# Shared expert of a two-layer block: two token chunks in the two halves of one bank, zero-padded down weights

## The chip, the cores and the metric

The kernel is one program on one core of a Trainium2 chip. The metric is device time in microseconds of that core. TensorE is called PE here, VectorE DVE, ScalarE ACT, GpSimd POOL and SyncE SP; SP issues nearly all DMAs.

## The reference, cut to what matters

Input x is (2, 1024, 128) in fp32, 2048 tokens. Two layers follow one another; each adds to x an attention part and a feed-forward part, both from a normalised x. The first has 16 heads with softmax and an FP4-quantised feed-forward. The second has a linear attention with 4 heads and a mixture of 160 experts (8 chosen per token) beside one shared expert:

```
xn = layernorm(x)
x  = x + attention_0(xn) + ffn_fp4(xn)
xn = layernorm(x)
routed = sum over 8 chosen experts: weight * (silu(xn @ w_gate[e].T) @ w_down[e].T)
shared = silu(xn @ w_gate_shared.T) @ w_down_shared.T      # 128 -> 64 -> 128
x  = x + linear_attention_1(xn) + routed + shared
```

The change touches `shared` only. Its hidden size INTER is 64, half of the 128 partitions.

## The kernel before, in words

Five engine programs run side by side and are held together by semaphores. The order of the work on each engine is written out by hand; each engine's queue is in order. The tokens are 16 tiles of 128 (NT), 4 groups of 4 tiles (GT, NG), or 4 chunks of 512 columns (CH).

*Setup, up to some 45 us.* PE transposes the loaded weights into bank 0 (lines 1624 to 1627); the last one, of the shared down weights `shd_raw` (128 x 64), signals `w2T_pe`. ACT waits for that and copies out `outT`, `rT`, `shgT` and `shdT` (lines 626 to 630), and goes on with `h_T(2)`, `h_T(3)` and the heads. PE's `qkv(2)` waits for `h_T(2)`. POOL begins with the identity matrix `ident`, before its memsets.

*First layer, up to some 330 us.* 171 exponentials of ACT (line 615) run beside PE's scores and values, with other work slotted in by a table of positions.

*The join, 330 to 392 us.* PE runs, in this order: routing products, ranks, `k_T`, `q_T`, `v_tiles`; `shared_gate(0)`, `shared_gate(1)`; transposes of the exponentiated keys (`exp_T`); `context`; `weights_T(0)` to `weights_T(5)`, the transposes of the first expert weights, one bank, each waiting for the eviction of the one before; `attn_shared(0)`; `shared_gate(2)`; `combine_T(2)`; `attn_shared(1)`; `shared_gate(3)`; `attn_shared(2)`; `attn_shared(3)`. `shared_gate(c)` multiplies chunk c of the normalised inputs XT by `shgT` into 64 partitions of bank 4 or 5 (line 1769). ACT's `shared(c)` applies silu from there into SHS (line 719). `attn_shared(g)` makes, for each of the four tiles of group g, two products that add into one place: queries times the mixed context (line 1780), and SHS times `shdT` (line 1781). DVE's `x2(g)` adds the bank to X. Behind `x2(3)` DVE runs `rows(1)`, the row numbers of the second half of the scatter, and then `weigh(0)`, the first expert tile.

ACT's order there is `exp_T`, `by_expert(0)`, `exp_k(1)`, `exp_T`, `shared(0)`, `shared(1)`, `weights(0)` to `weights(3)`, `by_expert(1)`, `weights(4)`, `weights(5)`, `shared(2)`, `by_expert(2)`, `shared(3)`. When `by_expert(2)` is done SP stores the table of combination weights to memory (lines 412, 413), waits for it, and loads it back in broadcast form, a pair of experts at a time (`load_combine`, line 394, tile CWB). POOL meanwhile scatters normalised rows into the expert inputs, 80 indirect DMAs (line 527), the first 40 behind `rows(0)`, the others behind `rows(1)`.

*The experts, 387 us to the end.* Six of the sixteen tiles of tokens (768 columns) go through all 80 pairs of experts, two tiles of 384 columns per pair (`gate` line 1869, `silu` line 774, `weigh` line 1315, `down` line 1875), 60 steps before and 100 after a middle part. In the middle part (482 to 580 us) the scattered rows of the other ten tiles come back as 40 blocks of expert inputs (line 398, tile `Hn` in the trace), are transposed (line 1907), and go through their experts. SP waits at step 49 for all scatters, then issues the first four of these loads. At the end POOL gathers results and DVE adds them.

Many tiles of the join live in the memory of the expert weights W, so the trace shows SHS, Q1, `mix` and others as W.

Of the kernel before, what the change touches and what calls it, by code (L numbers as in the profile page):

```python
# [4 lines left out]
F32 = mybir.dt.float32  # L5
# [5 lines left out]
ACT = mybir.ActivationFunctionType  # L11
AX = mybir.AxisListType

P = 128


def two_block_layer_kernel(
# [10 lines left out]
    CH = 512  # L28
# [20 lines left out]
    NE, INTER, _ = e_gate.shape  # L49
# [28 lines left out]
    with es:  # L78
        def sb(name, shape, dt, stack=es):
            return stack.enter_context(nc.sbuf_tensor(name, shape, dt))  # L80

        def sem(name):
            return es.enter_context(nc.semaphore(name))
# [4 lines left out]
        def bank(k):  # L88
            return PS[:, k, :]


        ident = sb("ident", [P, P], F32)
# [20 lines left out]
        shd_raw = sb("shd_raw", [P, INTER], F32)  # L113
        rT = sb("rT", [P, NE], F32)
        shgT = sb("shgT", [P, INTER], F32)
        shdT = sb("shdT", [INTER, P], F32)
        nb = sb("nb", [P, NT], F32)
        rank_own = sb("rank_own", [P, P], BF16)
        rank_all = sb("rank_all", [P, P], BF16)
# [64 lines left out]
        XT = sb("XT", [P, T], F32, ph1)  # L184
# [40 lines left out]
        def mid(n):  # L225
            taken[0] += n
            return Wf[:, taken[0] - n:taken[0]]
# [11 lines left out]
        SHS = mid(2 * CH).rearrange("p (c n) -> p c n", c=2)  # L239
# [26 lines left out]
        S = {n: sem(n) for n in names}  # L266
# [192 lines left out]
        def _(pool):  # L459

            nc.gpsimd.memset(ident[:, :], 0.0)
            pool.drain()
            nc.gpsimd.affine_select(out=ident[:, :], in_=ident[:, :], compare_op=ALU.not_equal, fill=1.0,
                                    base=0, pattern=[[-1, P]], channel_multiplier=1).then_inc(S["consts"], 1)
# [16 lines left out]
            for g in range(NG):  # L481
                pool.wait_ge(S["r1_dve"], g // CB + 1)
                for t in range(GT * g, GT * g + GT):
                    last = nc.gpsimd.tensor_scalar(XN[:, t, :], X[:, t, :], mv[:, t, 0:1], ir[:, 0, t:t + 1],
                                                   ALU.subtract, ALU.mult)
# [31 lines left out]
            for h in range(H1):  # L517
                r = slice(HD1 * h, HD1 * h + HD1)
                last = nc.gpsimd.memset(hmask[r, r], 1.0)
# [15 lines left out]
            for b in range(NBT):  # L535
# [4 lines left out]
                for j in range(QB):  # L540
                    at = pool.snap(mine[j], min_val=0, max_val=2 * P * (NP - 1))
                    last = nc.gpsimd.tensor_copy(WGb[:, b % 2, P * j:P * j + P], Wf[:, bass.ds(at, P)])  # L542
# [17 lines left out]
        def _(act):  # L560
            def copy(dst, src):
                return nc.scalar.activation(dst, src, ACT.Copy)  # L562
# [8 lines left out]
            def h_T(g):  # L571
                act.wait_ge(S["hT_pe"], g + 1)
                nc.scalar.activation(HT[:, CH * g:CH * g + CH], bank(2 + g % 2), ACT.Identity,
                                     bias=cols[:, 1:2], scale=cols[:, 0:1]).then_inc(S["hT_act"], 1)
# [52 lines left out]
            copy(outT[:, :], bank(1)[:, 0:D])  # L627
            copy(rT[:, :], bank(0)[:, 0:NE])
            copy(shgT[:, :], bank(0)[:, NE:NE + INTER])
            copy(shdT[:, :], bank(0)[0:INTER, 256:256 + P]).then_inc(S["w2T_act"], 1)  # L630
            h_T(2)
            h_T(3)
            heads(2)
# [57 lines left out]
            def by_expert(r):  # L691
                act.wait_ge(S["ct_pe"], r + 1)
                c = slice(2 * P * r, 2 * P * r + 2 * P)
                copy(CWT[:, 0, c], bank(7)[:, 0:2 * P])
                copy(CWT[0:NE2, 1, c], bank(7)[0:NE2, 2 * P:4 * P]).then_inc(S["ct_act"], 1)
# [16 lines left out]
                copy(EKt[:, GT * g:GT * g + GT, :], bank(k).rearrange("p (t n) -> p t n", t=GT))\  # L712
                    .then_inc(S["ekT_act"], 1)

            def shared(c):
                act.wait_ge(S["sh_pe"], c + 1)
                if c >= 2:
                    act.wait_ge(S["at_pe"], c - 1)
                nc.scalar.activation(SHS[0:INTER, c % 2, :], bank(4 + c % 2)[0:INTER, :], ACT.Silu)\
                    .then_inc(S["sh_act"], 1)  # L720

            def weights(n):
                act.wait_ge(S["wT2_pe"], n + 1)
                copy(W[:, 2 * n:2 * n + 2, :, :].rearrange("p a k n -> p (a k n)"), weight_bank(n))\
                    .then_inc(S["wev_act"], 1)
# [29 lines left out]
            exp_T(2, 0)  # L755
            exp_T(3, 1)
            shared(0)
            shared(1)
            weights(0)
            weights(1)  # L760
            weights(2)
# [1 line left out]
            by_expert(1)  # L763
            weights(4)
            weights(5)
            shared(2)
            by_expert(2)
            shared(3)

            def silu(g):  # L770
                act.wait_ge(S["g_pe"], g + 1)
# [665 lines left out]
        def _(pe):  # L1437
            MM, TR = nc.tensor.matmul, nc.tensor.transpose
# [4 lines left out]
            for a in range(3):  # L1443
                last = TR(bank(0)[:, P * a:P * a + P], qkvw_raw[:, a, :], ident[:, :])
            last.then_inc(S["wT_pe"], 1)

            def h_T(g):
                pe.wait_ge(S["h_dve"], g + 1)
                if g >= 2:
                    pe.wait_ge(S["hT_act"], g - 1)  # L1450
                for j in range(GT):
                    last = TR(bank(2 + g % 2)[:, P * j:P * j + P], Hn[:, GT * g + j, :], ident[:, :])
                last.then_inc(S["hT_pe"], 1)
# [170 lines left out]
            for a in range(2):  # L1624
                TR(bank(0)[:, 80 * a:80 * a + 80], rt_raw[:, a, :], ident[0:80, 0:80])
            TR(bank(0)[:, NE:NE + INTER], shg_raw[:, :], ident[0:INTER, 0:INTER])
            TR(bank(0)[0:INTER, 256:256 + P], shd_raw[:, :], ident[:, :]).then_inc(S["w2T_pe"], 1)
            h_T(2)
            h_T(3)
            qkv(2)  # L1630
# [88 lines left out]
            def combine_T(r):  # L1719
                if r == 0:  # L1720
                    pe.wait_ge(S["z_act"], NRS)
                else:
                    pe.wait_ge(S["ct_act"], r)
                pe.wait_ge(S["cp_dve"], r + 1)
                for t in range(2):
                    w = cw[:, r, t, :]
                    TR(bank(7)[:, P * t:P * t + P], w[:, 0:P], ident[:, :])
                    last = TR(bank(7)[0:NE2, P * (2 + t):P * (3 + t)], w[:, P:NE], ident[:, :])
                last.then_inc(S["ct_pe"], 1)
# [33 lines left out]
                pe.wait_ge(S["cx_dve"], b + 1)  # L1763
                MM(bank(b)[:, 0:P], ctxs[:, b, :], wo1[:, :], start=True, stop=True).then_inc(S["mix_pe"], 1)

            def shared_gate(c):
                if c >= 2:
                    pe.wait_ge(S["sh_act"], c - 1)
                MM(bank(4 + c % 2)[0:INTER, :], shgT[:, :], XT[:, CH * c:CH * c + CH],
                   start=True, stop=True).then_inc(S["sh_pe"], 1)  # L1770

            def attn_shared(g):
                if g >= 2:
                    pe.wait_ge(S["x2_dve"], g - 1)
                pe.wait_ge(S["mix_dve"], min(g + 1, B))
                pe.wait_ge(S["sh_act"], g + 1)
                for j in range(GT):
                    t = GT * g + j
                    o = bank(g % 2)[:, P * j:P * j + P]
                    MM(o, Q1[:, P * t:P * t + P], mix[:, t // NB, :], start=True, stop=False)  # L1780
                    last = MM(o, SHS[0:INTER, g % 2, P * j:P * j + P], shdT[:, :], start=False, stop=True)  # L1781
                last.then_inc(S["at_pe"], 1)

            def evicted(n):
# [45 lines left out]
            rank(4)  # L1830
            pe.wait_ge(S["pr_act"], NT // 2)
            shared_gate(0)
            shared_gate(1)
            pe.wait_ge(S["ek_act"], 1)
            exp_T(0, 0)
            exp_T(1, 1)
# [16 lines left out]
            mix_w(1)  # L1853
            weights_T(5)
            attn_shared(0)
            shared_gate(2)
            combine_T(2)
            attn_shared(1)
            shared_gate(3)
            attn_shared(2)  # L1860
            attn_shared(3)

# [108 lines left out]
            for c in range(DC):  # L1971
# [3 lines left out]
                for j in range(ND // DC):  # L1975
                    n = ND // DC * c + j
                    last = TR(bank(4 + c)[:, P * j:P * j + P], MT[:, P * n:P * n + P], ident[:, :])
# [32 lines left out]
```

## Time and profile before

| | us |
|---|---|
| runs of the kernel | 711.8, 712.5, 714.51 (median 712.5) |
| profiled execution, its own time | 716.39 |
| its span (first to last instruction) | 714.5 |
| PE busy | 663.1 (93%) |
| ACT busy | 469.5 (66%) |
| DVE busy | 463.1 (65%) |
| POOL busy | 228.1 (32%) |
| mean granted clock of PE | 0.982 of full |

The page follows one execution. Busy times are of instructions that compute; PEld is PE's weight load, which can lie beside a matmul. A row of a timeline reads: start, length of the group, engine, line, operation, output and inputs, shape (for PE rows x columns of the array, then partitions x elements of the moving tile), count, and in brackets the idle time before it and what ended it. An fp32 matmul is two PE instructions, an fp32 transpose one.

### The profile page before, as it was taken

To read this page: it belongs to the slowest core of one execution; us is meant where nothing else is said; L and a number is where in the kernel's file an instruction comes from. 1 tells how busy PE (TensorE), PEld (TensorE's weight loads), DVE (VectorE), ACT (ScalarE), POOL (GpSimd) and SP (SyncE) were. 2 spreads that over 40 slices of the span, in tenths; PEclk is the share of its full clock that TensorE was granted. 3 is DMA by queue.
4 is the path that set the end of the run, shared out by engine and by line. 5 is a ranking of instruction groups with operands and counts; after the bars stand their busy time and mean duration, and the time that the engine had idled before them with its cause. 6 is when DMAs were issued, how large, how long until landed. Compare 5 with 4: busy or idle time off the path is not lost.

```text
span 714.5 us, 12754 instructions
## 1 busy us (share of the span) xinstructions
PE 663.1 (93%) x4092; PEld 378.4 (53%) x4092; DVE 463.1 (65%) x1335; ACT 469.5 (66%) x665; POOL 228.1 (32%) x374
## 2 busy tenths in 40 slices
PE   5858899999999999799978999999999999999998
PEld 3512222222222222498755666668999975555554
DVE  7788867552855778557553676666565655666764
ACT  4759989899999999567551344446777753333332
POOL 1740000000000000000057777724444327777740
PEclk9969999999999999999999999999999999999999
DMA  8999920000000000001035899986777747887773
GB/s 240 380 301 277 345 81 1 1 1 1 2 1 0 1 2 0 1 1 61 1 92 168 262 281 272 290 255 191 218 224 222 224 147 202 203 207 204 205 188 104
DMA packets 81720, 104.68 MB, mean 147 GB/s; under 512 B 28982, under 2 KB 45654, under 8 KB 81654
## 3 DMA queue, kind: packets, MB, share of 16 engines
q1 hardware_dynamic: 76534, 93.36, 44.3%
q0 software_dynamic: 5120, 10.50, 5.3%
q8 instruction: 34, 0.56, 0.3%
q14 instruction: 32, 0.26, 0.1%
HBM read 70.83 MB, written 43.48 MB: 160 GB/s over the span
## 4 chain that ended last, share of the span: by engine, by line
PE 70%; DVE 12%; ACT 10%; issue 5%; DVEq 2%; POOL 0%; POOLq 0%; ACTq 0%
PE PS L1875 15%; PE PS L1869 14%; ACT E L615 8%; PE PS L1511 6%; PE PS L1926 5%; PE PS L1916 5%; PE PS L1907 3%; PE PS L1796 2%; PE PS L1497 2%; PE PS L1655 2%; PE PS L1560 2%; PE PS L1463 2%; PE PS L1585 1%; PE PS L1781 1%; PE PS L1780 1%
## 5 line engine op out<-in xcount | busy, mean ns | idle before, releaser
L615 ACT ACTIVATE E<-PS 128x1536 f32<-128x1536 f32 x171 | 233.8, 1522 | 15.6 <-PE PS L1497 15.1
L774 ACT ACTIVATE SI<-PS 128x384 f32<-128x384 f32 x160 | 78.4, 490 | 129.2 <-PE PS L1869 116.5
L1511 PE MATMUL PS<-E,VS 128*32 128x512 f32 x1024 | 137.1, 616 | 1.2 <-DVE OS L959 1.2
L1315 DVE TENSOR_TENSOR HM<-SI,CWB 128x384 f32<-128x384 f32 x160 | 88.8, 557 | 67.9 <-ACT SI L774 67.2
L1875 PE MATMUL PS<-HM,W 128*128 128x384 f32 x320 | 129.9, 490 | 2.5 <-DVE HM L1315 2.5
L1869 PE MATMUL PS<-XT,W 128*128 128x384 f32 x320 | 129.4, 489 | 0.0
L527 POOL DMA_INDIRECT expert_inputs<-XN,rows_i x80 | 81.0, 1012 | 57.2 <-DVE rows_i L1267 33.1
L1875 PEld LDWEIGHTS PS<-HM,W 128*128 128x128 f32 x320 | 61.0, 192 | 44.8 <-issue 3.7
L1497 PE MATMUL PS<-QT,KT 32*128 32x512 f16 x512 | 66.8, 388 | 12.0 <-ACT E L615 10.5
L1497 PEld LDWEIGHTS PS<-QT,KT 32*128 32x128 f16 x512 | 16.5, 91 | 114.1 <-ACT E L615 96.0
L1869 PEld LDWEIGHTS PS<-XT,W 128*128 128x128 f32 x320 | 58.1, 191 | 32.8 <-issue 0.3
L472 POOL COPY VS<-V 128x256 f32<-128x256 f32 x8 | 4.3, 545 | 206.9 <-PE PS L1511 188.9
L1380 DVE SCALAR_TENSOR_TENSOR hTb<-at_slot,even_to,PS 128x128 f32<-128x128 f32 x160 | 44.9, 344 | 38.4 <-ACT PS L793 38.4
L542 POOL COPY XT<-W 128x128 f32 x160 | 40.9, 299 | 67.1 <-PE PS L1916 53.6
L1926 PE MATMUL PS<-W,hTb 128*128 x320 | 43.8, 280 | 0.3 <-DVE hTb L1380 0.3
L1916 PE MATMUL PS<-HT,XT 128*128 128x128 f32 x320 | 42.3, 275 | 0.0
L1511 PEld LDWEIGHTS PS<-E,VS 128*32 128x32 f32 x1024 | 21.6, 109 | 35.7 <-issue 35.5
L1926 PEld LDWEIGHTS PS<-W,hTb 128*128 128x128 f32 x320 | 38.8, 191 | 1.3 <-issue 1.3
L1916 PEld LDWEIGHTS PS<-HT,XT 128*128 128x128 f32 x320 | 39.0, 192 | 0.3
L553 POOL DMA_INDIRECT XN<-expert_outputs,rows_i x32 | 31.4, 980 | 20.3 <-DMA expert_outputs<-w_raw 10.8
L562 ACT ACTIVATE W<-PS 128x512 f32<-128x512 f32 (+2 forms) x41 | 22.3, 563 | 20.2 <-PE PS L1796 13.8
L553 POOL DMA_INDIRECT Hn<-expert_outputs,rows_i x32 | 31.5, 985 | 9.8 <-issue 9.8
(296 smaller groups left out, 960.9 us busy)
## 6 DMA issues: line engine op xcount, KB each, us to landing
CWB<-combine_weights SPq DMA_DIRECT2D x160, 192.0 KB, 3.8
expert_inputs<-zeros SPq DMA_DIRECT2D x8, 1280.0 KB, 14.3
w_raw<-expert_weights SPq DMA_DIRECT2D x40, 256.0 KB, 4.5
Hn<-expert_inputs SPq DMA_DIRECT2D x40, 256.0 KB, 3.0
expert_outputs<-w_raw SPq DMA_DIRECT2D x40, 256.0 KB, 3.3
expert_weights<-in_L_ffn_w_gate_dram SPq DMA_DIRECT2D x4, 1280.0 KB, 9.4
expert_weights<-in_L_ffn_w_down_dram SPq DMA_DIRECT2D x8, 640.0 KB, 8.6
expert_outputs<-zeros SPq DMA_DIRECT2D x1, 5120.0 KB, 18.0
```

The source lines that it names most:

```text
L527: pool.indirect_dma_start(out=xs_dram, out_offset=bass.IndirectOffsetOnAxis(ap=rows_i[:, t, k:k + 1], axis=0), in_=XN[:, TS0 + t, :], in_o ...
L553: pool.indirect_dma_start(out=YG[t % YSLOTS][:, k, :], out_offset=None, in_=y_dram, in_offset=bass.IndirectOffsetOnAxis(ap=rows_i[:, t, k: ...
L615: nc.scalar.activation(E[:, g % RING, 0:w, :], PS[:, 3 * (g % 2):3 * (g % 2) + w, :], ACT.Exp, scale=SCALE0).then_inc(S["exp_act"], 1)
L774: nc.scalar.activation(SI[:, g % 2, :], gate_bank(g)[:, 0:DW], ACT.Silu).then_inc(S["s_act"], 1)
L1315: TT(HM[:, g % 4, :], SI[:, g % 2, :], CWB[:, w % 4, DW * c:DW * c + DW], ALU.mult)\
L1380: last = STT(hTb[:, b % 2, P * j:P * j + P], at_slot[:, :], even_to[:, n:n + 1], bank(2 + b % 2)[:, P * j:P * j + P], ALU.is_lt, ALU.mult)
L1497: last = MM(bank(3 * (g % 2) + u % 3), KT[r, n, P * k:P * k + P], QT[r, n, CH * c:CH * c + CH], start=True, stop=True)
L1511: last = MM(PS[32 * c:32 * c + 32, 6, :], VS[:, s, k, c, :], E[:, u // 3 % RING, u % 3, :], start=(k == 0), stop=(k == NB - 1), skip_group ...
L1869: MM(gate_bank(g)[:, 0:DW], W[:, w, 0, :], XT[:, DW * c:DW * c + DW], start=True, stop=True)\
L1875: MM(bank(c)[:, 0:DW], W[:, w, 1, :], HM[:, g % 4, :], start=(w == 0), stop=(w == NP - 1), skip_group_check=True).then_inc(S["d_pe"], 1)
L1916: last = MM(bank(2 + b % 2)[:, P * j:P * j + P], WGb[:, b % 2, P * j:P * j + P], xsT[:, b % 2, P * j:P * j + P], start=True, stop=True)
L1926: last = MM(bank(4 + b % 2)[:, P * j:P * j + P], hTb[:, b % 2, P * j:P * j + P], Wd[:, bass.ds(at[j], P)], start=True, stop=True)
```

## The change

The gate products of chunks 0 and 1 go into partitions 0 to 63 and 64 to 127 of bank 4, those of chunks 2 and 3 likewise into bank 5. One silu over 128 partitions serves each pair. SHS then holds a pair of chunks, one above the other, and the product with the down weights reads all 128 partitions; the down weights are held twice, with zeros in the half that belongs to the other chunk. For this the weights are transposed a second time into partitions 64 to 127, and the tile is zeroed at the start. `shared_gate(1)` (chunks 2 and 3) stands where `shared_gate(2)` stood, `shared_gate(3)` is gone, and on ACT `shared(1)` stands where `shared(2)` stood.

```diff
-        shdT = sb("shdT", [INTER, P], F32)
+        shdT = sb("shdT", [P, 2, P], F32)
...
             nc.gpsimd.memset(ident[:, :], 0.0)
+            nc.gpsimd.memset(shdT[:, :, :], 0.0)
             pool.drain()
...
-            copy(shdT[:, :], bank(0)[0:INTER, 256:256 + P]).then_inc(S["w2T_act"], 1)
+            copy(shdT[0:INTER, 0, :], bank(0)[0:INTER, 256:256 + P])
+            copy(shdT[INTER:P, 1, :], bank(0)[INTER:P, 256 + P:256 + 2 * P]).then_inc(S["w2T_act"], 1)
...
-            def shared(c):
-                act.wait_ge(S["sh_pe"], c + 1)
-                if c >= 2:
-                    act.wait_ge(S["at_pe"], c - 1)
-                nc.scalar.activation(SHS[0:INTER, c % 2, :], bank(4 + c % 2)[0:INTER, :], ACT.Silu)\
-                    .then_inc(S["sh_act"], 1)
+            def shared(i):
+                act.wait_ge(S["sh_pe"], i + 1)
+                nc.scalar.activation(SHS[:, i, :], bank(4 + i), ACT.Silu).then_inc(S["sh_act"], 1)
...
             shared(0)
-            shared(1)
             weights(0)
...
-            shared(2)
+            shared(1)
             by_expert(2)
-            shared(3)
...
-            TR(bank(0)[0:INTER, 256:256 + P], shd_raw[:, :], ident[:, :]).then_inc(S["w2T_pe"], 1)
+            TR(bank(0)[0:INTER, 256:256 + P], shd_raw[:, :], ident[:, :])
+            MM(bank(0)[INTER:P, 256 + P:256 + 2 * P], shd_raw[:, :], ident[:, :], start=True, stop=True)\
+              .then_inc(S["w2T_pe"], 1)
...
-            def shared_gate(c):
-                if c >= 2:
-                    pe.wait_ge(S["sh_act"], c - 1)
-                MM(bank(4 + c % 2)[0:INTER, :], shgT[:, :], XT[:, CH * c:CH * c + CH],
-                   start=True, stop=True).then_inc(S["sh_pe"], 1)
+            def shared_gate(i):
+                for h in range(2):
+                    c = 2 * i + h
+                    last = MM(bank(4 + i)[INTER * h:INTER * h + INTER, :], shgT[:, :], XT[:, CH * c:CH * c + CH],
+                              start=True, stop=True)
+                last.then_inc(S["sh_pe"], 1)
...
-                pe.wait_ge(S["sh_act"], g + 1)
+                pe.wait_ge(S["sh_act"], g // 2 + 1)
...
-                    last = MM(o, SHS[0:INTER, g % 2, P * j:P * j + P], shdT[:, :], start=False, stop=True)
+                    last = MM(o, SHS[:, g // 2, P * j:P * j + P], shdT[:, g % 2, :], start=False, stop=True)
...
             shared_gate(0)
-            shared_gate(1)
...
             attn_shared(0)
-            shared_gate(2)
+            shared_gate(1)
             combine_T(2)
             attn_shared(1)
-            shared_gate(3)
             attn_shared(2)
```

## Rows read from the trace of the kernel before

**Rows 1.** The page: busy time by engine; costliest groups, with mean ns of one.

```profile
PE 663.1 (93%) x4092; PEld 378.4 (53%) x4092; DVE 463.1 (65%) x1335; ACT 469.5 (66%) x665; POOL 228.1 (32%) x374
...
L615 ACT ACTIVATE E<-PS 128x1536 f32<-128x1536 f32 x171 | 233.8, 1522 | 15.6 <-PE PS L1497 15.1
```

**Rows 2.** Windows of PE: stretch, length, busy (instructions touching it), clock, DMA share, GB/s.

```profile
354.39:356.26 1.87, 1.87 (x7) 1.00 0.00 0
366.34:368.12 1.78, 1.78 (x18) 1.00 0.79 200
...
374.60:375.61 1.01, 1.01 (x4) 1.00 0.08 28
376.10:379.33 3.23, 3.23 (x18) 1.00 0.55 184
...
380.33:387.00 6.67, 6.67 (x34) 1.00 0.76 213
389.85:392.39 2.54, 0.00 (x1) 0.96 0.15 52
```

**Rows 3.** The chain of waits, 354 to 397 us: start, length, engine, tile, line.

```profile
362.77 1.07 ACT W L719 x2
...
387.11 0.69 DVE X L1272
...
391.68 0.57 DVE HM L1315
```

**Rows 4.** Who waited for whom, PE, 482 us to the end: total, times, longest.

```profile
PE PS L1907 <- issue: 2.2, 7, 0.4
```

**Rows 5.** The timeline of PE inside the first group of `attn_shared`.

```profile
372.10 0.49 PE L1780 MATMUL PS<-W 128*128 128x128 f32 x2
372.52 0.48 PE L1781 MATMUL PS<-shdT,W 64*128 64x128 f32 x2
```

**Rows 6.** The timeline of PE in the attention stage, one step of four value products.

```profile
102.27 1.06 PE L1511 MATMUL PS<-E,VS 128*32 128x512 f32 x8
```

**Rows 7.** Window at that step's start: length, PE busy, PEld busy, clock, DMA.

```profile
102.27:102.40 0.13, 0.13 (x4) 0.13 (x8) 1.00 0.00 0
```

**Rows 8.** The timeline of DVE at the start, and of ACT and PE near 22 us.

```profile
3.86 1.63 DVE L829 BATCH_NORM_STATS2 stats<-X 128x6 f32<-128x128 f32 x8
...
22.33 0.29 ACT L562 ACTIVATE shdT<-PS 64x128 f32<-64x128 f32 x1
22.48 1.45 ACT L573 ACTIVATE HT<-PS,cols 128x512 f32<-128x512 f32 x2
...
23.32 0.59 PE L1463 MATMUL PS<-qkvT,HT 128*128 128x384 f32 x1 [0.62 <-ACT HT L573]
```

**Rows 9.** The timeline of ACT, SP's queue and PE: combination weights and expert inputs.

```profile
376.30 0.64 ACT L562 ACTIVATE W<-PS 128x256 f32<-128x256 f32 x2
380.58 12.60 SPq L394 DMA_DIRECT2D CWB<-combine_weights  x9
...
472.49 2.09 SPq L398 DMA_DIRECT2D Hn<-expert_inputs  x4
...
482.76 0.60 PE L1907 MATMUL PS<-ident,Hn 128*128 128x128 f32 x4
```

**Rows 10.** The tile CWB, 376 to 388 us: its eight loads.

```profile
DMA to landing us min/median/max: 4.6/5.0/5.1
```

**Rows 11.** Line 527, POOL's scatters: durations in ns, first and last start.

```profile
L527 POOL DMA_INDIRECT expert_inputs<-XN,rows_i x80: 954/959/1617, 362.4 to 466.3; - x80
```

**Rows 12.** DMA view, 469 to 470 and 472 to 475 us: scatter packets; loads' landing.

```profile
q0 software_dynamic: 26, 0.05, 12.5%
...
Hn<-expert_inputs SPq DMA_DIRECT2D x4, 256.0 KB, 4.7
```

**Rows 13.** Window after PE's pause: PE, PEld, DVE, ACT, POOL busy, clock, DMA.

```profile
392.30:395.00 2.70, 2.61 (x4) 1.50 (x5) 1.43 (x3) 0.96 (x2) 2.14 (x2) 0.50 0.34 125
```

## The prediction
> **What bounds the kernel now.** I read the page's busy shares first, then the chain of waits between 354 and 397 us, then PE's busy time in windows cut at its own instruction starts, and last the rows of ACT, DVE, SP and POOL around that stretch. The page gives PE 93% of the span [rows 1]. The edits sit in two places: four small instructions near 22 us, ahead of the attention stage, and the shared expert between 354 and 387 us, the join between the first layer and the experts. In that join PE is busy without a gap up to 387.00 [rows 2]. Then DVE adds the last group to X (387.11) and runs `rows(1)`, and only at 391.68 multiplies the first expert tile. PE meanwhile has run four gates and stands idle for 2.54 us [rows 2, 3]. So whatever PE saves before 387.00 moves everything behind it, if nothing else is late. From 482 us to the end PE waits 2.7 us in all, of which the largest entry is 2.2 us put down to issue [rows 4]: that part simply slides with its start.
>
> The stretch is made of these blocks [rows 2]. The second group of `attn_shared` (16 PE instructions, as each fp32 matmul is two) takes 3.23 us, and the first, from 371.37, as long; the last two groups together 6.67. A gate product of one chunk takes 1.01, with one more of that length at 379.33; the two at 354.39 together 1.87. `context(1)`, 16 instructions of the same 128-column size, takes only 1.78, which is 0.111 an instruction against 0.208 in the last two groups. (The counts are of instructions that touch the window, so they hold up to two neighbours.) The difference is the shape: `attn_shared` alternates between 128\*128 and 64\*128 matmuls, and each pair then starts 0.42 after the one before, with the size of the work unchanged [rows 5]; `context` keeps 128\*128 throughout.
>
> **The change, part by part.** All terms are differences to the profiled execution, 716.39 us (span 714.5).
>
> 1. *One tile shape in `attn_shared`.* The second product now reads all 128 partitions of SHS against a weight tile half of which is zeros, so all 64 instructions are 128\*128. At `context`'s rate a group costs 16 x 0.111 = 1.78 us. Groups 0 and 1 save 3.23 - 1.78 = 1.45 each, groups 2 and 3 save 6.67 - 3.56 = 3.11: together -6.0. Bounds: nothing (the rate has another cause, 0.208 stays) and -6.0. I take -6.0, since it is the rate of the nearest row, with stationary and moving tiles of the same size and all sums going into one place. As to the rule: the Trainium skill, page "TensorEngine Tiling (Array Packing)", section "Key Properties", says that a change of tiling mode drains the engine. The trace agrees, with 0.208 against 0.111 us an instruction; with no such rule this term would be 0, and with it it is -6.0.
>
> 2. *Gate products in column halves.* Two chunks go to partitions 0-63 and 64-127 of one bank. No 64-column pair stands in the trace; the nearest row is L1511, four products of 32 columns. Its eight instructions take 1.06 us, and four of them are in flight within the first 0.13 us [rows 6, 7], where eight such instructions one after another at a chunk's half of 0.5 us would take 4. So the column groups run beside each other. By that, two chunks cost about what one does: 1.01. By the serial end they cost 1.87, as now. At 354.39 that is a gain of 0.86, or 0. Later, one chunk at 374.60 becomes two (0 by the one, a loss of 0.86 by the other), and the chunk at 379.33 goes, -1.00. I take the concurrent end: -0.86 and -1.00, so -1.86 in all. The serial end is -0.14 in all.
>
>  A rule that speaks against it: the Trainium skill, "TensorE: Matmul & The Clock Gate", section "Step-by-step: what each phase is for", says that matmuls themselves stay in program order and only weight loads are pulled ahead. By it the second chunk's first half would wait for the first chunk's second half, and the pair would take about three halves, some 1.5 us. By this rule the whole term would be about -0.9. The L1511 row, with four in flight at once out of products that are also pairs, speaks for the full overlap.
>
>  The first of these gains lies on the path. ACT copies the transposed keys right behind PE there, then loads the silu table, runs the silus and evicts the first weights, and PE's weight transposes wait for each eviction. DVE's parts there (`context`, `choose(1)`, `choose(2)`) start from PE's results and move along.
>
> 3. *One silu for two chunks.* The two 64x512 silus take 1.07, spaced 0.48 [rows 3]. One over 128 partitions has the same 512 elements in each. The nearest 128x512 activations, `h_T`, take 1.45 for two [rows 8], so 0.67 apart. The saving is 0.48 (same cost as 64 partitions) down to 0.29; I take 0.48, as the length of an activation goes by elements per partition. It is on the path (between table load and first eviction). The later silu costs nothing: it runs while PE goes through group 1, and `attn_shared(2)` needs it only after that.
>
> 4. *Front.* PE gets one more product (two instructions) before `w2T_pe`, in another column mode than its neighbours; ACT gets one more copy. ACT's queue holds `h_T(2)` and `h_T(3)` behind these copies, and PE's `qkv(2)` waits for them (0.62 idle, [rows 8]); the heads, their square roots, DVE's splitting and the attention stage follow in a chain. The copy costs 0.16 (the spacing of `shdT` to `HT`). PE's product makes ACT wait, as the copies now start within 0.1 us of the transpose's end: 0.2 to 0.7. Sum 0.2 (if ACT's wait is absorbed) to 0.9; I take +0.5, near the middle. The memset of 128x256 on POOL costs nothing: it delays `ident` by some 0.3 us, and DVE, the first to use it, goes on only when X lands at 3.86 [rows 8]. If that cover were gone it would cost 0.3.
>
> 5. *What is late next.* (a) The weights of the combination. `by_expert(2)` stands behind the silu on ACT (the block at 376.30), then SP stores the table, waits, and issues loads from 380.58 [rows 9]; the first two land 4.6 to 5.1 us after their issues, the second issued half a microsecond later, about 386 [rows 10], and `weigh(0)` needs them. The chain moves earlier by 0.86 + 0.48 + 1.45 = 2.8 only, so to 383.2. DVE is ready for `weigh(0)` at 391.68 - 8.3 = 383.4. A tie; I price it 0 to 0.5, taking 0. (b) The scatter. POOL's 80 indirect DMAs start at 362.4 behind `rows(0)`, which this change doesn't touch, and follow one another to 466.3; their last packets are in the window 469:470 [rows 11, 12]. SP reached its wait for them at 472.49, too late to wait [rows 9]. It now reaches it at 464.2 and stands until about 469.5-470.5. The loads land a median of 4.7 later [rows 12], 474.2 to 475.2; PE wants the first at 482.76 - 8.3 = 474.5 [rows 9]. Behind the wait in SP's queue are only these loads and combination weights from pair 30 on, not needed before the second expert run. I take +0.3, bounds 0 and 1.8.
>
> Sum: -6.0 - 1.86 - 0.48 + 0.5 + 0 + 0.3 = -7.5. Profiled execution: 716.39 - 7.5 = 708.9. It was 3.9 above the median of the runs; the saving is in instructions, so it carries over whole: 712.5 - 7.5 = **705.0 us**.
>
> **Rivals.**
> - *The mode drain stays.* If PE's slow rate comes from the alternation of banks of weights or operands and not of shapes, term 1 is 0: -1.5, 711.0. For it: the product after the change still alternates two sources. Against it, [rows 5] beside [rows 2]: same columns, same size, half the rate.
> - *Column halves overlap in part.* The queue of PE takes instructions in order, so the first chunk's second half, which needs the same columns, holds back the second chunk: three halves of 0.5, 1.5 a pair instead of 1.01. Each of the two pairs costs 0.5 more, term 2 is -0.9, the sum -6.5: 706.0. The page named in term 2 states this order.
> - *Column halves don't overlap.* Term 2 is -0.14: the sum is -5.8, 706.7. For both: no 64-wide pair in the trace. Against both: [rows 6, 7].
> - *The transfers take it back.* Combination weights or scattered rows land 2 to 3 us late, with the DMA engines busy (share 0.76 in the window from 380.33, [rows 2]). A longer pause of PE has a second price: after the 2.54 us pause PE ran at a granted clock of 0.50, the 1.2 GHz level, for the whole window 392.30 to 395.00 [rows 13], which costs half of 2.7 us; a second such stretch would cost 1.4 more. Together 2 to 4 us: 707 to 709, say 708.
> - *Slower.* The front delay is paid not once but again and again. Attention is 171 exponentials whose turn lasts 1.37 us (233.8 / 171, [rows 1]), with DVE and PE side jobs slotted between them; a side job that comes late by its wait costs a turn. Six missed turns (8.2 us) cancel the gain, from there on it is a loss; with eight it is 712.5 - 7.5 + 11 = 716. Against it: everything in that stage starts from the same delayed heads, so the slots keep their distances.
>
> **How the numbers follow.** Forecast 0.62, own range 703.6 to 706.5; halves overlap in part 0.07, not at all 0.06; transfers 0.13; drain stays 0.08; slower 0.04. A measurement here tells 0.5% (3.6 us) from no change. 706.0, 706.7 and 708 are on the faster side (708.9 is the edge); the drain case is within it. Faster 0.87, same 0.10, slower 0.03. Range 703.0 to 708.8: it leaves out the drain case, the slower one, and part of the transfers.
>
> **What would show it.** In the profile after: `attn_shared` groups of about 1.8 us with only 128\*128 shapes; L1769's successor with four instructions in about 1 us, not 1.9; one silu of 128x512 ahead of the first weights; `weigh(0)` near 384 and the PE pause before it again about 2.5 us; L1463 of `qkv(2)` near 23.8 instead of 23.32. Wrong would be: groups still above 3 us, a pause above 3.5 us at the first `down`, or PE waiting for the expert inputs near 475.

## The result and the profile after

The kernel after is faster: 707.3 us against 715.5 us, medians of eight runs each, ratio 0.988 with a 95% interval of 0.985 to 0.992. The kernel before took 711.8 to 718.0 in these eight runs, where the three at hand for the prediction had a median of 712.5. The forecast, 705.0 on that median, is a ratio of 0.9895; as a time it is 2.3 us low, and as a difference it is 7.5 us where the medians differ by 8.2. The profiled execution has a span of 707.0 us against 714.5, 7.5 less; the forecast sum was 7.5.

The page's first rows, of the kernel after. PE's busy time falls by 5.8 us against [rows 1], and ACT has one instruction less.

```profile
span 707.0 us, 12756 instructions
...
PE 657.3 (93%) x4094; PEld 376.2 (53%) x4094; DVE 462.4 (65%) x1335; ACT 468.7 (66%) x664; POOL 228.4 (32%) x375
```

The windows of PE in the kernel after: stretch, length, busy time (instructions touching it), granted clock, DMA share, GB/s. They answer to [rows 2].

```profile
355.78:356.80 1.02, 1.02 (x7) 1.00 0.00 0
355.90:356.20 0.30, 0.30 (x2) 1.00 0.00 0
371.45:373.33 1.88, 1.88 (x19) 1.00 0.19 65
373.33:374.34 1.01, 1.01 (x6) 1.00 0.03 8
374.83:376.62 1.79, 1.79 (x19) 1.00 0.20 66
376.62:380.19 3.57, 3.57 (x34) 1.00 0.53 183
382.94:385.67 2.73, 0.01 (x1) 1.00 0.91 275
```

The pair of gate products takes 1.02 us where the two chunks took 1.87, and in its middle two instructions are in flight at once. The groups of `attn_shared` take 1.88, 1.79 and, for the last two, 3.57, where they took 3.23, 3.23 and 6.67. The pause ahead of the first `down` is 2.73 us, as it was 2.54. From the first gate product to the first gate of the experts it was 387.00 - 354.39 = 32.61 us and is 380.19 - 355.78 = 24.41: the join is 8.2 us shorter.

The timeline of PE inside a group shows the cause of the rate; it answers to [rows 5]. Both products now have one shape, and a pair starts 0.22 after the one before, not 0.42.

```profile
371.89 0.39 PE L1780 MATMUL PS<-W 128*128 128x128 f32 x2
372.12 0.39 PE L1781 MATMUL PS<-shdT,W 128*128 128x128 f32 x2
```

The chain of waits between 354 and 390 us in the kernel after holds one silu behind the table load and then the first weights' eviction, where [rows 3] had two silus in 1.07:

```profile
362.02 1.28 ACT L719
363.31 0.60 ACT W L719
363.91 0.50 ACT W L563
```

The front has become longer. This is the timeline of ACT and PE near 22 us; it answers to [rows 8]. ACT now waits 0.22 for the added product, copies twice into `shdT`, and PE's `qkv(2)` waits 0.88 instead of 0.62.

```profile
22.07 0.28 ACT L563 ACTIVATE V<-PS 128x128 f32<-128x128 f32 x1
22.11 0.43 PE L1625 MATMUL PS<-ident,shd_raw 128*64 128x128 f32 x2
22.58 0.28 ACT L563 ACTIVATE outT<-PS 128x128 f32<-128x128 f32 x1 [0.22 <-PE PS L1625]
...
23.04 0.56 ACT L563 ACTIVATE shdT<-PS 64x128 f32<-64x128 f32 x2
23.62 1.44 ACT L574 ACTIVATE HT<-PS,cols 128x512 f32<-128x512 f32 x2
...
24.45 0.59 PE L1460 MATMUL PS<-qkvT,HT 128*128 128x384 f32 x1 [0.88 <-ACT HT L574]
```

From the V copy ahead of the block to `qkv(2)` it is 24.45 - 22.07 = 2.38 us. Before it was 23.32 - 21.73 = 1.59 (a V copy starts at 21.73 there). The front thus costs 0.8 us. The 0.34 us by which the V copy itself is later is no part of it: in the profiles of all kernels here that copy starts anywhere from 21.7 to 22.9, with or without the edits at the front.

The books of the profiled execution close as follows, each as later (+) or earlier (-) than before: +0.34 ahead of the edits, +0.78 front, +0.27 attention stage, -8.20 join, +0.09 pause, +0.10 up to the first expert inputs (482.76, now 476.14), -0.94 from there to the end of the last `down`. The sum is -7.56. Neither the attention stage nor the middle part holds an edit; the experiments show how far both scatter.

### The profile page after: what moved, and what is told of

It reads as the page before. It is cut to its first block, busy times and chain, and to the rows that moved or that the text cites. A ratio compares the mean times of both kernels' runs of the same rounds, so it can differ in the third digit from the quotient of the medians.

```text
span 707.0 us, 12756 instructions
## 1 busy us (share of the span) xinstructions
PE 657.3 (93%) x4094; PEld 376.2 (53%) x4094; DVE 462.4 (65%) x1335; ACT 468.7 (66%) x664; POOL 228.4 (32%) x375
## 4 chain that ended last, share of the span: by engine, by line
PE 71%; DVE 12%; ACT 10%; issue 5%; DVEq 1%; POOL 0%; POOLq 0%; ACTq 0%
PE PS L1873 15%; PE PS L1867 14%; ACT E L616 8%; PE PS L1508 7%; PE PS L1924 5%; PE PS L1914 5%; PE PS L1494 3%; PE PS L1905 3%; PE PS L1796 3%; PE PS L1557 2%; PE PS L1654 2%; PE PS L1460 2%; PE PS L1582 1%; PE PS L1462 1%; DVE qy L881 1%
## 5 line engine op out<-in xcount | busy, mean ns | idle before, releaser
L1508 PEld LDWEIGHTS PS<-E,VS 128*32 128x32 f32 x1024 | 21.7, 110 | 36.7 <-issue 36.5
```

What stands on the lines that cost most here:

```text
L1508: last = MM(PS[32 * c:32 * c + 32, 6, :], VS[:, s, k, c, :], E[:, u // 3 % RING, u % 3, :], start=(k == 0), stop=(k == NB - 1), skip_group ...
```

## The experiments

In each profile I measure the same distances: *front*, from the last V copy ahead of `h_T(2)` to `qkv(2)`; *join*, from the first `attn_shared` to the experts' first gate (15.63 us before, 8.74 after); and *pause*, PE's idle time ahead of the first `down`. They repeat far better than whole times, whose ratios carry 0.3 to 0.6% either way. Each time stands beside the median of the kernel before in runs made along with it on the same chip; that is why this median is 714.0, 714.2 or 714.6. Lines left out of an edit are marked by `...`.

**1. The padding alone.** The kernel before, with zeros in the upper halves of SHS and of the weights; gate products and silus as before.

```diff
+            nc.gpsimd.memset(shdT[:, :], 0.0)
...
+            nc.gpsimd.memset(SHS[INTER:P, :, :], 0.0)
...
-                    last = MM(o, SHS[0:INTER, g % 2, P * j:P * j + P], shdT[:, :], start=False, stop=True)
+                    last = MM(o, SHS[:, g % 2, P * j:P * j + P], shdT[:, :], start=False, stop=True)
```

> The kernel before with only the zero padding: the products with the down weights read all 128 partitions (upper halves of SHS and of the down weights set to zero), gate products and silus stay one chunk each in partitions 0 to 63, no second copy of the weights. Theory (the drain at a change of tile shape is the main term): groups of attn_shared of 1.8 us instead of 3.23 and 3.33, PE's gates of the experts start about 6.0 us earlier, ratio to before about 0.9915. Rival (the slow rate is due to the alternation of two sources): groups stay at 3.2 to 3.3 us, no difference. The halves of a bank, if they carry the gain: no difference either.

Measured: 709.35 us against 714.0, ratio 0.993 (0.990 to 0.995). The join takes 9.93 us, 5.7 less. The windows of PE over the first, the second, and the last two groups:

```profile
372.74:374.54 1.80, 1.80 (x18) 1.00 0.11 36
376.11:377.90 1.79, 1.79 (x18) 1.00 0.20 66
379.00:382.67 3.67, 3.67 (x33) 1.00 0.41 103
```

The rate belongs to the tile shape; two sources still alternate and cost nothing. This part alone brings 5.7 of the 8.2 us.

**2. All but the padding.** The kernel after, whose second product reads only the 64 partitions of its chunk.

```diff
-                    last = MM(o, SHS[:, g // 2, P * j:P * j + P], shdT[:, g % 2, :], start=False, stop=True)
+                    r = slice(INTER * (g % 2), INTER * (g % 2) + INTER)
+                    last = MM(o, SHS[r, g // 2, P * j:P * j + P], shdT[r, 0, :], start=False, stop=True)
```

> The kernel after without the zero padding: the second product reads only the 64 partitions that hold its chunk, against weights in the same partitions; column halves, one silu and second copy of the weights stay. Theory: groups of attn_shared back at 3.2 to 3.3 us, so the time is 6 us above the kernel after, and against before -1.86 (halves) - 0.48 (silu) + 0.8 (front) = -1.5 us, ratio 0.998. Rival (halves carry the gain): as fast as the kernel after, 0.988.

Measured: 712.8 against 714.0, ratio 1.000 (0.997 to 1.0025). The join is 14.64 us, 1.0 below before: the gate product that is gone, and no more. The groups are slow again:

```profile
369.62:372.86 3.24, 3.24 (x19) 1.00 0.18 61
377.69:384.26 6.57, 6.57 (x33) 1.00 0.53 167
```

**3. Another order, no zeros.** The kernel before, with the four 128-row products of a group first and then the four 64-row ones. In this run every product of the first four carried the start flag, and three of four tiles lost the queries' part of their sum.

```diff
-                    MM(o, Q1[...], mix[...], start=True, stop=False)
-                    last = MM(o, SHS[...], shdT[:, :], start=False, stop=True)
+                    MM(bank(g % 2)[:, P * j:P * j + P], Q1[...], mix[...],
+                       start=True, stop=True, skip_group_check=True)
+                for j in range(GT):
+                    last = MM(bank(g % 2)[:, P * j:P * j + P], SHS[...], shdT[:, :],
+                              start=False, stop=True, skip_group_check=True)
```

> The kernel before with only the order inside attn_shared changed: first the four products of 128 rows, then the four of 64 rows, so two changes of shape a group instead of eight. Same work, no zeros. Theory (a price per change of shape, (3.33 - 1.79) / 8 = 0.19 us each): a group costs 1.79 + 2 x 0.19 = 2.2 us, 4 x 1.1 = 4.5 us saved, ratio 0.994. Rival (64-row products are slow themselves, about 0.3 us instead of 0.22 whatever their neighbours): groups stay above 2.9 us, at most 1.5 us saved.

Measured: 708.7 against 714.0, ratio 0.992 (0.990 to 0.995), join 10.99 us, 4.6 less. The timeline of PE, first group:

```profile
370.89 1.06 PE L1779 MATMUL PS<-W 128*128 128x128 f32 x8
371.88 1.16 PE L1782 MATMUL PS<-shdT,W 64*128 64x128 f32 x8
372.96 1.07 PE L1769 MATMUL PS<-XT,shgT 128*64 128x512 f32 x2
```

Eight instructions of 64 rows fit into 1.08 us, start to start with the next line, just as eight of 128 rows into 0.99. So 64-row products are not slow; changes of shape are. In this group the instructions start 0.11 us apart on either side of the change, and the two gaps at the change are 0.205 and 0.213: the price of one change is spread over two gaps, 0.09 and 0.10 us more. A group costs 3.33 us with eight changes and 1.79 with none, which is 0.19 a change, and 2.1 to 2.2 with two.

**4. The same order with one start flag to a bank.** The edit is against run 3.

```diff
-                       start=True, stop=True, skip_group_check=True)
+                       start=(j == 0), stop=True, skip_group_check=True)
```

> The grouped order of attn_shared once more (the kernel before, four products of 128 rows, then four of 64), with the start flag on the first product of a bank alone, so that the later ones write into columns not yet written and each second product adds to its first. Same instructions and same expected time as the grouped order before: groups of about 2.1 us, 4.6 us saved, ratio 0.993. Rival for the time (the flag matters to the rate): groups of another length than in that run.

Measured: 707.6 against 714.6, ratio 0.991 (0.989 to 0.994), join 10.99 us again; this one adds up all tiles. Windows of its first and last group:

```profile
369.28:371.40 2.12, 2.12 (x19) 1.00 0.18 62
378.10:380.27 2.17, 2.17 (x18) 1.00 0.35 131
```

**5. The front left out.** The kernel after without the second transposition and its copy.

```diff
-            MM(bank(0)[INTER:P, 256 + P:256 + 2 * P], shd_raw[:, :], ident[:, :], start=True, stop=True)
...
-            copy(shdT[INTER:P, 1, :], bank(0)[INTER:P, 256 + P:256 + 2 * P])
```

> The kernel after without the second transposition of the down weights and its copy near 22 us (the second chunk of each pair thus gets no shared expert). Theory: the front costs 0.8 us (qkv(2) started 1.13 us later than before, of which 0.35 lay ahead of the edits), and it carries through to the end: qkv(2)'s first product about 0.8 us earlier in its distance to the V copy ahead of the weights' copies, and the time 0.8 us below the kernel after. Rival: attention takes the delay up, the join starts at the same distance as in the kernel after, 0.

Measured: 707.5 against 714.0, ratio 0.991 (0.987 to 0.995), which can't tell 0.8 us. The distance can: the front is 1.60 us again, and the join 8.74.

```profile
22.19 0.28 ACT L563 ACTIVATE V<-PS 128x128 f32<-128x128 f32 x1
...
23.79 0.91 PE L1459 MATMUL PS<-qkvT,HT 128*128 128x384 f32 x2 [0.62 <-ACT HT L574]
```

Does it carry through attention? To the first exponential all of it does: that starts 16.64 or 16.65 us behind the V copy in the five profiles with the front of the kernel after (after, runs 2, 7, 8, 10), and 15.85 to 15.88 in the five with the short front (before, runs 1, 3, 4, 5). Further on less is certain. From the V copy to the last exponential there are 268.4, 268.4 and 268.1 us in the three profiles with the front of the kernel after and, inside attention, the same long stretch at half clock and no other (runs 2, 7, 8), against 267.7 and 267.6 with the short front (runs 3, 5). By these 0.6 of the 0.8 us arrive. But run 1, with the short front and one such long stretch too, takes 268.7; there the stretch begins 1.1 us behind the first exponential, and in runs 3 and 5 within 0.1 of it. That the place of the stretch makes the difference is not shown, so how much of the 0.8 us reaches the join stays open.

**6. The small weights off the path.** The kernel after, with the transposes behind `h_T(3)` on PE and the copies ahead of the first exponential on ACT. The edit in outline, PE's order on the left and ACT's on the right:

```diff
 # PE                                # ACT
+            h_T(2)                  -            (wait for w2T_pe, five copies)
+            h_T(3)                               h_T(2)
             (transposes)                         ...
-            h_T(2)                               head_roots(3)
-            h_T(3)                  +            (wait for w2T_pe, five copies)
```

> The kernel after with the small weights' block off the front's path: PE transposes them behind h_T(3), where it waits for ACT anyway, and ACT copies them out behind head_roots(3), ahead of its first exponential, where it then stands idle for 4.5 us. Theory (front delay carries through): qkv(2) starts 0.78 + 0.60 = 1.4 us earlier in its distance to the V copy before it, and so does the join; the time is 1.4 us below the kernel after. Rival (DVE's chain of head splitting or the later copies take it back): qkv(2) earlier, the first first_heads_T not, 0.

Measured: 705.2 against 714.2, ratio 0.987 (0.981 to 0.9925). The front is 1.27 us, 1.1 shorter than after and 0.3 shorter than before, and the last exponential comes 267.4 us after the V copy, 0.9 us earlier than in runs 2, 7 and 8. The first exponential is only 0.2 us earlier (16.44 behind the V copy), as the copies now stand ahead of it. The theory's 1.4 was too high by what PE's `qkv(2)` waits for `h_T(2)` anyway:

```profile
21.96 0.28 ACT L563 ACTIVATE V<-PS 128x128 f32<-128x128 f32 x1
22.12 1.46 ACT L574 ACTIVATE HT<-PS,cols 128x512 f32<-128x512 f32 x2
...
23.23 0.91 PE L1460 MATMUL PS<-qkvT,HT 128*128 128x384 f32 x2
```

**7. rows(1) earlier.** The kernel after, with DVE's `rows(1)` behind `x2(0)`.

```diff
-            for g in range(NG):
+            x2(0)
+            rows(1)
+            for g in range(1, NG):
                 x2(g)
-            rows(1)
```

> The kernel after with DVE's rows(1) moved from behind x2(3) to behind x2(0). Theory (the combination weights land in a tie with rows(1)): attn_shared(3) waits 0.5 us for x2(1); weigh(0) is then bound by the landing of CWB, 0.4 to 0.5 us earlier than in the kernel after, so PE's pause ahead of the first down stays about 2 us and the time falls by at most 0.5 us. Rival (the loads have slack): weigh(0) starts 3 us earlier, right behind x2(3), and PE's pause falls below 0.5 us.

Measured: 704.6 against 714.2, ratio 0.987 (0.982 to 0.993). `weigh(0)` starts 3.06 us behind the first gate instead of 4.78, and is now bound by the combination weights. The timeline of DVE:

```profile
382.03 1.10 DVE L1313 TENSOR_TENSOR HM<-SI,CWB 128x384 f32<-128x384 f32 x2 [2.17 <-DMA CWB<-combine_weights]
```

Both expectations miss: the weights had 1.3 us of slack behind the 0.45 that the join lost, more than the tie's 0.5 and less than 3. In this run they landed 8.0 us after the store began (374.02 to 382.03). In the kernel after the same 8.0 from 375.69 give 383.7, when DVE came to `weigh(0)` at 384.97.

**8. And the combination first.** The same, with `combine_T(2)` and `by_expert(2)` ahead of the second pair and its silu.

```diff
             attn_shared(0)
+            combine_T(2)
             shared_gate(1)
-            combine_T(2)
...
+            by_expert(2)
             shared(1)
-            by_expert(2)
```

> The same, and combine_T(2) and by_expert(2) ahead of the second pair of gate products and its silu, which lie on the path of the combination weights. Theory: by_expert(2) ends 1.6 us earlier, CWB lands 1.6 us earlier, and weigh(0) follows it: 2.0 us below the kernel after, PE's pause near 1 us. Rival (slack): nothing beyond the run with rows(1) early.

Measured: 703.1 against 714.2, ratio 0.985 (0.979 to 0.990). `weigh(0)` starts 1.9 us behind the first gate, and the pause is gone: the first `down` follows the fourth gate. So the chain of the combination weights is real and bound the pause in run 7. But PE now waits further on. The waits of PE between 466 and 700 us:

```profile
PE PS L1906 <- DMA Hn<-expert_inputs: 1.2, 1, 1.2
```

**9. All three moves.** Runs 6, 7 and 8 together.

> The kernel after with all three moves: small weights later, rows(1) behind x2(0), combine_T(2) and by_expert(2) first. Theory: 1.4 + 2.0 = 3.4 us below the kernel after, ratio to before 0.984; with the shorter pause possibly no stretch at half clock behind the first down, which would give 1.5 more. Rival (scatters bind once the join is this early: SP already waits 4.7 us for them): PE waits for the expert inputs at its first inputs_T, and about 2 of the 3.4 us are lost there.

Measured: 702.7 against 714.2, ratio 0.9845 (0.980 to 0.989), the lowest median, though not apart from run 8. Front 1.27, pause none. PE waits 1.2 us for the expert inputs, and SP stands 7.0 us for the scatter, 4.7 in the kernel after:

```profile
SPq L398 <- DMA expert_inputs<-XN,rows_i: 7.0, 1, 7.0
```

**10 and 11. The kernel after and all three moves, side by side on one chip.**

> The kernel after, unchanged, on the chip of the next run, for its ratio to before and for its distance to it. Expected 0.988 to 0.990, join (first attn_shared to the experts' first gate) 8.74 us.

> The kernel with all three moves, unchanged, beside the kernel after: 1.0 (front, as carried through in the profiles) + 2.9 (pause ahead of the first down) + 0 to 1.6 (no stretch at half clock there) - 1.2 (expert inputs) = 2.7 to 4.3 us below it. Rival (the gain of the earlier join is handed back to the scatter): under 1.5 us.

Measured: 705.9 us (ratio 0.989, 0.9865 to 0.992) for the kernel after and 704.4 us (0.986, 0.9825 to 0.989) for the three moves. The join of the kernel after is 8.75 us again. The distance of 1.5 us is less than the 2.7 expected, the intervals overlap, and the two profiles have equal spans (702.1 and 702.0). Up to the first `down` the second is 1.3 us ahead: the front and the attention stage give 0.5 and the pause 2.9, but a stretch at half clock costs 1.6 between the first gate product and `attn_shared(0)`, and the join with `rows(1)` inside is 0.45 longer. (Run 10 has such a stretch at 296.1, where it costs nothing: from the last exponential to the first gate product both take 61.51 us.) From that `down` to the first expert inputs the second gains another 1.5, as it has no stretch at half clock there. From those inputs to the last `down` it loses 2.6, of which at most 1.9 are waits for late inputs; the rest is not explained:

```profile
PE PS L1906 <- DMA Hn<-expert_inputs: 1.9, 2, 1.7
```

So a version with all three moves may be the better one, by 1.5 to 3 us by the medians. The runs don't separate it from the kernel after, and part of its gain does go to the scatter.

## Why the prediction came out as it did

- *One tile shape: right in cause, 6.0 forecast, 5.9 measured* (1.35, 1.44 and 3.10 in the groups). Group 0 keeps 0.1 for the change of shape into the gate product. Run 1 excludes the rival that the sources' alternation makes it slow; runs 3 and 4 show that it is the change of shape and not the 64 rows. The Trainium skill's rule ("TensorEngine Tiling (Array Packing)", "Key Properties"), that changing the tiling mode drains the engine, agrees with 0.19 us for each change here.
- *Column halves: right.* 1.85 measured, 1.86 forecast. The pair costs 1.02 us, against 1.01 for one chunk, so neither rival stands. The four instructions start in two pairs, 7 ns apart inside a pair and 0.48 us from pair to pair. The Trainium skill ("TensorE: Matmul & The Clock Gate", "Step-by-step: what each phase is for") says that matmuls stay in program order. The forecast's rival read this so that the second chunk's first half waits for the first chunk's second half, which would make 1.5 us; the trace excludes that reading. Whether program order itself was kept it can't tell, as its rows don't name the chunk.
- *One silu: right.* 0.49 us from silu to eviction, where two took 0.97; 0.48 was forecast.
- *Front: the step that was mis-sized.* 0.5 forecast, 0.78 measured, within the bounds of 0.2 and 0.9. ACT's later start on the block was as taken: 22.58 - 22.07 = 0.51 us behind the V copy against 0.16 before, so 0.35. The copy was not. From the first copy into `shdT` to `h_T(2)`'s first function it is 23.62 - 23.04 = 0.58 us where one copy took 0.16, so the second costs 0.42, and the forecast had priced it at that 0.16. Runs 6 and 7 have the same 0.58 from the first of the two to the next instruction; run 5, with one copy, has 0.16 again. The delay did not multiply, as the slower rival had it: from `qkv(2)` to the first gate product the kernel after takes 0.27 us more than before, not the six turns or 8.2 us that would cancel the gain.
- *Combination weights: the cost was right (nothing), the reason too tight.* They were called a tie; run 7 shows 1.3 us of slack.
- *Scatter: the step that failed.* SP did wait 4.7 us for it, as forecast, but PE did not, and 0.3 us was charged. Both ends of that sum were off. The forecast had PE want the loads 8.3 us earlier than before, at 474.5, which left out its own front term; PE wanted them at 476.14, only 6.6 earlier, as the start (0.34), the front (0.78), the attention stage (0.27) and the stretch behind the join (0.19) all stand against the 8.2 of the join. And SP issued them at 470.54, 5.6 us ahead of that, while the view of the tile in the kernel after has them landing in less:

```profile
DMA to landing us min/median/max: 2.8/3.5/4.4
```

 The forecast took 4.7, the median from an execution in which they were issued beside combination weights; now SP issues them alone, after its wait. Even 4.7 would have been in time for 476.14. In runs 8, 9 and 11, where PE comes earlier still, the mechanism appears with 1.2 to 1.9 us of waiting; in run 7 and in run 10, the kernel after, it does not.

So the two missed terms are +0.28 and -0.3 and cancel, and the sum of the edits is -8.2 + 0.8 = -7.4. That they cancel is luck, and the profiled -7.5 agrees to 0.1 only because the scatter of other parts (+0.34, +0.27, +0.19 and -0.94) nearly cancels too. From the expert inputs to the end of the last `down` the profiles of all these kernels differ by up to 4 us (224.5 to 228.8, the last with 1.9 of run 11's wait in it) with no edit there.

## What to carry to other kernels

Where small matmuls of different row counts alternate, count the changes of tile shape, not only the columns: here each cost 0.19 us, nearly as much as an fp32 product itself (two instructions of 0.11), and padding with zeros, or sorting the products by shape, removes them. Two products that use half of the columns cost one if they stand next to each other in the two halves. After an edit that makes a stretch shorter, look for transfers that start by their own clock, as the scatter does here: they set the next bound.

## What the runs showed of the hardware

*The stretches at half clock move.* Each profile has stretches of 3.4 us at a granted clock of 0.50 (1.2 GHz), but not in the same places. In the kernel after one lies at 303.90, behind the last exponential, in the first layer's feed-forward part; in run 6 it lies at 361.70 instead, inside the join, right where PE waits for evictions. Windows of PE, first of the kernel after, then of run 6:

```profile
303.90:307.30 3.40, 3.40 (x18) 0.50 0.02 5
355.78:371.45 15.67, 11.32 (x91) 1.00 0.30 88
292.64:355.78 63.14, 59.82 (x454) 0.97 0.06 18
```

```profile
361.70:365.10 3.40, 3.40 (x18) 0.50 0.62 190
350.91:368.20 17.29, 12.94 (x89) 0.90 0.29 84
289.39:350.91 61.52, 58.18 (x455) 1.00 0.06 19
```

The same instructions take 15.67 or 17.29 us, and 63.14 or 61.52: a stretch costs 1.6 us in both places, and in run 10, at 296.1, nothing. Besides a long one at the start of attention and one at the very end, which all profiles have, the kernel before and runs 1 and 4 have three of them, the kernel after four (at 95.7, 126.4, 303.9 and 385.8), runs 2, 3, 5, 6 and 10 two, and runs 7, 8, 9 and 11 one. Runs 10 and after are the same kernel, so such a difference between two profiles need not be an effect of a change. Whether the pause ahead of the first `down` causes one there stays open: before, after and runs 1, 2, 4, 5, 6 and 10 have one beginning between 0.3 us ahead of that `down` and 1.2 us behind it, run 3 has the pause and none, and runs 7, 8, 9 and 11 have a short pause or none and no stretch. Its price can be read: from that `down` to the first expert inputs it is 90.3 to 90.5 us in the eight with it and 88.8 in runs 3 and 7, which have neither the stretch nor a wait for inputs, so 1.6 again.

*The start flag works on more than its own columns.* In run 3 four products with the flag stood in one bank ahead of the four that add to them, and three of the four sums lost their first part: the output is off by a relative error of 0.10044, and the reference without the queries' part in the first three tiles of each group is off by the same 0.10044. So the flag of a later product made the second products of earlier columns write over instead of add. With the flag on the first product alone (run 4) all sums are whole, at the same speed.

*Two copies that don't overlap.* ACT's copies here start 0.10 to 0.19 us apart, though each lasts about 0.28, so neighbours overlap. The two 64x128 copies into `shdT` don't: the second starts 0.28 us behind the first, and the next instruction 0.30 behind the second, 0.58 in all. What makes them differ (one tile, one PSUM bank read twice, or other partitions) was not tried. That nothing overlaps with the end of the second copy either, which alone works on partitions 64 to 127, speaks for the partitions.
